# Three-layer attention kernel: both value products between the two score visits, fronts one part per tick, the context normalised on POOL

## The edit

In PE's list, the half 0 of the value products moves from the end of a unit's own tick to the next tick, beside half 1, and both stand between the two score visits (`keyed_scores` and `scores` of half 0 ahead of them, those of half 1 behind). The transposes and projections then follow in one block: the maximum, the attention output (now of unit `tick - 2`), the projection (now of unit `tick - 3`), the steps of the fronts, and at the end the transpose of the value products. The steps of a front now lie on ticks -9 to -5 before its group's first unit, where they lay on -10 to -4. ACT, DVE, POOL and the store queue have their lists in the order that goes with it. The normalisation of the context from the third group on (groups 2 and 3 of layer 0 and the four of layer 2) is now two POOL operations on 128x512, a subtraction and a multiplication, where it was four DVE operations on 128x128. The ticks of the MLP's steps are other ones too.

```diff
@@ -193,10 +193,10 @@
 
         FIRST = -6
         LAST = 57
-        UP_AT = (41, 42, 44, 44, 44, 45, 46, 46, 48, 48, 49, 50, 51, 52, 52, 53)
-        DOWN_AT = (49, 50, 51, 51, 53, 54, 55, 56)
+        UP_AT = (41, 42, 43, 44, 45, 46, 46, 47, 49, 49, 50, 50, 53, 53, 53, 53)
+        DOWN_AT = (49, 50, 51, 51, 52, 52, 54, 54)
         GELU_AT = (48, 49, 51)
-        ADD_AT = (50, 52, 52, 52, 53, 53, 53, 54)
+        ADD_AT = (50, 51, 52, 52, 53, 53, 54, 54)
         ACT_NORMS = (0,)
         FOLD_AT = (-1, 4, 6)
 
...
@@ -379,20 +379,18 @@
                 else:
                     sp.dma_start(w2[:, :, :], L1_xcond_W_mlp2.rearrange("(c p) n -> p c n", p=H)).then_inc(loaded["w2"], 16)
             for tick in range(FIRST, LAST):
-                g = attention(front(tick, -6))
+                g = attention(front(tick, -5))
                 if g is not None:
                     move_parts(g, 0, True)
-                g = attention(front(tick, -6))
+                    move_parts(g, 1, False)
+                g = attention(front(tick, -4))
                 if g is not None:
                     move_parts(g, 1, True)
-                g = attention(front(tick, -4))
-                if g is not None:
-                    move_parts(g, 1, False)
-                g = attention(front(tick, -8))
-                if g is not None:
-                    move_parts(g, 0, False)
                 if unit(tick + 2):
                     move_max(tick + 2)
+                g = attention(front(tick, -6))
+                if g is not None:
+                    move_parts(g, 0, False)
                 if 0 <= tick - FIRST - 0 < 7:
                     load_later(tick - FIRST - 0)
                 if tick == 0:
@@ -597,44 +595,43 @@
             scores(0, 0)
             scores(0, 1)
             for tick in range(FIRST, LAST):
-                if unit(tick - 1):
-                    attend(tick - 1, 1)
+                if unit(tick):
+                    keyed_scores(tick, 0)
                 if unit(tick + 3) and tick + 3 > 0:
                     scores(tick + 3, 0)
+                if unit(tick - 1):
+                    attend(tick - 1, 0)
+                    attend(tick - 1, 1)
                 if unit(tick):
-                    keyed_scores(tick, 0)
+                    keyed_scores(tick, 1)
+                if unit(tick + 3) and tick + 3 > 0:
+                    scores(tick + 3, 1)
                 if unit(tick + 2):
                     turn_max(tick + 2)
-                g = front(tick, -8, 1)
-                if g is not None and g > 1:
-                    transpose_normed(g, 1)
+                if unit(tick - 2):
+                    turn_attn(tick - 2)
+                if unit(tick - 3):
+                    project_out(tick - 3)
                 if tick == 1:
                     gates()
-                if unit(tick - 2):
-                    project_out(tick - 2)
-                g = front(tick, -9)
+                g = front(tick, -8)
                 if g is not None and g > 1:
                     transpose_normed(g, 0)
-                g = attention(front(tick, -7))
-                if g is not None:
-                    project_qk(g, 1)
-                if unit(tick - 1):
-                    turn_summed(tick - 1)
-                if unit(tick):
-                    keyed_scores(tick, 1)
                 for n in range(B // 2):
                     if DOWN_AT[n] == tick:
                         mlp_down(n // 2, n % 2)
-                if unit(tick + 3) and tick + 3 > 0:
-                    scores(tick + 3, 1)
-                g = attention(front(tick, -8))
+                g = attention(front(tick, -7))
                 if g is not None:
                     project_qk(g, 0)
-                g = attention(front(tick, -7))
+                g = front(tick, -7, 1)
+                if g is not None and g > 1:
+                    transpose_normed(g, 1)
+                g = attention(front(tick, -6))
+                if g is not None:
+                    project_qk(g, 1)
+                g = attention(front(tick, -5))
                 if g is not None:
                     project_v(g)
-                if unit(tick - 1):
-                    turn_attn(tick - 1)
                 for n in range(MLP * B // PER):
                     if UP_AT[n] == tick:
                         mlp_up(n // MLP, n % MLP)
@@ -643,8 +640,8 @@
                 for s in range(LAYERS):
                     if FOLD_AT[s] == tick:
                         fold_bias(s)
-                if unit(tick):
-                    attend(tick, 0)
+                if unit(tick - 1):
+                    turn_summed(tick - 1)
                 if -3 <= tick < 0:
                     keep_busy(10)
 
@@ -801,40 +798,38 @@
             copy_values(0)
             clear_values(1)
             for tick in range(FIRST, LAST):
+                if unit(tick):
+                    exponentials(tick, 0)
                 if unit(tick - 1):
                     copy_summed(tick - 1)
-                if unit(tick):
-                    exponentials(tick, 0)
-                g = front(tick, -9)
-                if g is not None:
-                    modulate(g, 0, True)
-                g = attention(front(tick, -7))
-                if g is not None:
-                    first_part(g, 1)
-                g = front(tick, -8, 1)
-                if g is not None:
-                    modulate(g, 1, True)
-                g = front(tick, -8, 1)
-                if g is not None:
-                    modulate(g, 1, False)
+                g = attention(front(tick, -4))
+                if g is not None:
+                    copy_values(g)
+                g = front(tick, -7)
+                if g is not None:
+                    modulate(g, 0, False)
                 if unit(tick):
                     exponentials(tick, 1)
                 if tick in GELU_AT:
                     activate_hidden(GELU_AT.index(tick))
-                g = front(tick, -10)
+                if unit(tick - 2):
+                    copy_attn_t(tick - 2)
+                g = front(tick, -9)
                 if g is not None and g > 1:
                     normalise_act(g, 0)
-                g = attention(front(tick, -8))
+                g = front(tick, -8)
+                if g is not None:
+                    modulate(g, 0, True)
+                g = attention(front(tick, -7))
                 if g is not None:
                     first_part(g, 0)
-                if unit(tick - 1):
-                    copy_attn_t(tick - 1)
-                g = attention(front(tick, -7))
-                if g is not None:
-                    copy_values(g)
-                g = front(tick, -9)
-                if g is not None:
-                    modulate(g, 0, False)
+                g = front(tick, -7, 1)
+                if g is not None:
+                    modulate(g, 1, True)
+                    modulate(g, 1, False)
+                g = attention(front(tick, -6))
+                if g is not None:
+                    first_part(g, 1)
                 if tick == -2:
                     clear_values(2)
                 for n in range(MLP * B // PER):
@@ -1041,31 +1036,31 @@
             row_max(0, 1)
             fill_stack(2)
             for tick in range(FIRST, LAST):
-                g = front(tick, -10)
+                if unit(tick - 2):
+                    divide(tick - 2)
+                if unit(tick + 3) and tick + 3 > 0:
+                    row_max(tick + 3, 0)
+                g = front(tick, -9)
                 if g is not None and g > 1:
                     norm_stats(g, 0)
                 if unit(tick + 3) and tick + 3 > 0:
-                    row_max(tick + 3, 0)
-                if unit(tick - 2):
-                    add_branch(tick - 2)
+                    row_max(tick + 3, 1)
+                if unit(tick + 2):
+                    copy_max_rows(tick + 2)
+                if unit(tick - 3):
+                    add_branch(tick - 3)
                 if tick == 1:
                     copy_gates()
-                if unit(tick + 2):
-                    copy_max_rows(tick + 2)
-                if unit(tick - 1):
-                    divide(tick - 1)
                 g = attention(front(tick, -7))
                 if g is not None:
+                    leave_rest(g, 0)
+                g = attention(front(tick, -6))
+                if g is not None:
                     leave_rest(g, 1)
-                if unit(tick + 3) and tick + 3 > 0:
-                    row_max(tick + 3, 1)
-                g = front(tick, -9, 1)
-                if g is not None and g > 1:
-                    normalise(g, 1)
                 for n in range(B // 2):
                     if ADD_AT[n] == tick:
                         add_mlp(n)
-                g = front(tick, -10, 1)
+                g = front(tick, -9, 1)
                 if g is not None and g > 1:
```

(138 more changed lines are left out.)

4 lines of the change are left out of this document (1 added, 3 removed).

## The computation

```python
# layer 0 (cross): x = x + attend(ada_ln(x) Wq, ada_ln(ctx) Wkv) Wp
# layer 1 (self):  x = x + gate_a * attend(qkv(modulate(ln(x)))) W_proj
# layer 2 (cross): x = x + attend(ln(x) W_qc, ln(ctx) W_kvc) W_cproj
# MLP:             x = x + gate_m * (gelu(modulate(ln(x)) W1 + b1) W2 + b2)
attn_w = softmax(einsum('bhqd,bhkd->bhqk', q, k) * scale)      # each layer
attn_out = einsum('bhqk,bhkd->bqhd', attn_w, v)
```

## The kernel as it stood

| | before |
|---|---|
| median of 3 runs | 290.88 us (288.31 to 292.39) |
| profiled execution, its own time | 290.73 us |
| its span in the profile | 288.9 us |
| PE busy | 245.2 us (85%) |
| DVE busy | 218.6 us (76%) |
| ACT busy | 216.0 us (75%) |
| POOL busy | 136.2 us (47%) |
| chain that ended last | PE 41%, ACT 20%, DVE 12%, issue 12%, POOL 7%, DMA 4% |

### Its profile

The page is one execution under the profiler, slowest core; times in us unless marked ns, Lnnn a source line. Parts: engine busy times, 40 slices in busy tenths (PEclk is TensorE's granted clock), DMA queues, the critical chain, the costliest instruction groups (busy, mean ns, idle before and its releaser), DMA issues.

```text
span 288.9 us, 10146 instructions
## 1 busy us (share of the span) xinstructions
PE 245.2 (85%) x3817; PEld 171.5 (59%) x3817; DVE 218.6 (76%) x456; ACT 216.0 (75%) x399; POOL 136.2 (47%) x286
## 2 busy tenths in 40 slices
PE   1837668998899888998999899998999798888995
PEld 1523445766667566575666666676666465555865
DVE  7887786997878878888889999898997777312323
ACT  5317277896978869789788887888879688899940
POOL 8350723835446154473765838557276163430500
PEclk9985999999999999999999999999999999999999
DMA  6085975543445435453234423334223200000112
GB/s 199 13 191 139 232 149 146 149 113 90 129 120 145 122 82 133 113 136 85 67 108 106 121 58 84 103 96 115 58 74 100 58 5 6 3 2 0 36 51 60
DMA packets 34223, 27.44 MB, mean 95 GB/s; under 512 B 4904, under 2 KB 33920, under 8 KB 34176
## 3 DMA queue, kind: packets, MB, share of 16 engines
q1 hardware_dynamic: 32678, 25.54, 34.2%
q10 hardware_dynamic: 1498, 1.26, 1.8%
HBM read 6.46 MB, written 1.06 MB: 26 GB/s over the span
## 4 chain that ended last, share of the span: by engine, by line
PE 41%; ACT 20%; DVE 12%; issue 12%; POOL 7%; DMA 4%; SPq 1%; ACTq 1%; POOLq 0%; DVEq 0%
PE all_ps L473 8%; PE all_ps L538 6%; ACT probs L751 6%; ACT normed L717 5%; PE keyed_ps L524 5%; POOL parts L1144 4%; PE score_ps L499 4%; PE all_ps L585 4%; PE all_ps L574 3%; PE all_ps L559 3%; DVE rest L934 3%; DVE neg_max L942 3%; ACT parts L731 2%; DVE normed L919 2%; PE all_ps L463 2%
## 5 line engine op out<-in xcount | busy, mean ns | idle before, releaser
L942 DVE TENSOR_REDUCE neg_max<-score_ps 128x8 f32<-128x1024 f32 x96 | 117.3, 1222 | 19.5 <-PE score_ps L499 18.6
L751 ACT ACTIVATE probs<-keyed_ps 128x1024 f32<-128x1024 f32 x96 | 98.4, 1025 | 21.3 <-PE keyed_ps L524 16.8
L538 PE MATMUL all_ps<-probs,values 128*32 128x128 f32 x1536 | 54.6, 277 | 0.8 <-ACT probs L751 0.5
L538 PEld LDWEIGHTS all_ps<-probs,values 128*32 128x32 f32 x1536 | 37.9, 109 | 17.5 <-issue 8.6
L524 PE MATMUL keyed_ps<-stack_q,stack_k 64*128 64x128 bf16 x768 | 37.9, 217 | 8.0 <-ACT probs L751 6.1
L499 PE MATMUL score_ps<-stack_k,stack_q 62*128 62x128 bf16 x768 | 38.2, 219 | 5.3 <-issue 2.5
L1129 POOL CAST max_parts<-neg_max 128x16 bf16<-128x16 f32 x48 | 9.9, 206 | 65.2 <-DVE neg_max L942 65.2
L524 PEld LDWEIGHTS keyed_ps<-stack_q,stack_k 64*128 64x128 bf16 x768 | 23.5, 94 | 18.7 <-ACT probs L751 14.2
L499 PEld LDWEIGHTS score_ps<-stack_k,stack_q 62*128 62x128 bf16 x768 | 23.9, 95 | 15.8 <-issue 10.4
L1112 POOL TENSOR_TENSOR rstd<-var_eps,minus_half 128x4 f32<-128x4 f32 x24 | 24.4, 1017 | 18.2 <-DVE var_eps L907 18.0
L473 PE MATMUL all_ps<-normed_t,w_qk 128*128 128x512 f32 x48 | 28.9, 696 | 0.0
(11 more groups left out here) (112 smaller groups left out, 404.0 us busy)
## 6 DMA issues: line engine op xcount, KB each, us to landing
stack_q<-parts SPq DMA_DIRECT2D x72, 128.0 KB, 2.5
stack_k<-parts SPq DMA_DIRECT2D x66, 128.0 KB, 2.9
gate<-gate_d SPq DMA_DIRECT2D x16, 128.0 KB, 3.2
stack_q<-max_rows SPq DMA_DIRECT2D x96, 4.0 KB
xs<-in_x_dram SPq DMA_DIRECT2D x4, 256.0 KB, 3.2
cs<-in_ctx_dram SPq DMA_DIRECT2D x4, 256.0 KB, 4.3
out_dram<-xs SPq DMA_DIRECT2D x8, 128.0 KB, 1.8
stack_k<-parts ACTq DMA_DIRECT2D x6, 128.0 KB, 3.2
```

The lines of the kernel that those rows point to most:

```text
L538: mm = pe.matmul(ps[QUAD * a:QUAD * (a + 1), c * T:(c + 1) * T], values[:, u // PER % STACKS, u % PER * PAIRS + CP * c + a, 2 * e:2 * e + ...
L751: act.activation(probs[:, n % 3, :], keyed_ps[:, :, :].rearrange("t e n -> t (e n)"), ACT.Exp, scale=float(D) ** -0.5).then_inc(probs_read ...
L942: dve.tensor_reduce(neg_max[:, u % 2, :, CP * c:CP * (c + 1)], score_ps[:, :, :].rearrange("t e (a k) -> t e a k", k=T), AX.X, ALU.max, ne ...
```

## Forecast, written ahead of the run

The prediction took PE to bound the kernel where the change acts. From 290.9 us it took 9.5 us of PE's waits and added 1.5 us for the entry to the MLP: 282.9 us, range 275.5 to 291.5 us.

## Timing with the edit

The edit cost 23.9% of the run time.

| | before | after |
|---|---|---|
| median | 290.6 us (288.31 to 292.39) | 361.18 us (357.0 to 363.62) |
| ratio | | 1.2386, 95% interval 1.2233 to 1.2539 |
| profiled execution, its own time | 290.73 us | 363.62 us |
| its span in the profile | 288.9 us | 361.8 us |
| PE busy | 245.2 us | 265.1 us |

The account below looks back on a forecast made before the run.

Parts of the forecast that it names:

- the sum itself, 290.9 - 9.5 + 1.5: Whole kernel: 290.9 us before, less 9.5 us of PE's waits, plus 1.5 us for the longer tail, gives 282.9 us.
- the rival of 297 us: Compact fronts overfill DVE and POOL; late key parts delay scores about 1 us in 11 groups; slower by over 2%: 0.13.
- PE bounds the kernel where the change acts: Middle stretch: PE is busy 28.4 of 30 us at full clock, DVE 27.5, ACT 24.6, POOL 18.2.
- PE waits ... 11.8 us in 40 ticks, two thirds of it won: PE's ticks: waits of 0.3 us a tick, about 14 us over 48, which the new order covers; 9.5 us won.
- the four waits: PE waits for exponentials 3.6 us, split maximum 3.4, copied attention output 2.4, divided one 2.4; all covered by the new order.
- the cost of changing between kinds of matmul: On PE: a cost that the waits don't show and the change can take; no size given.
- DVE isn't the bound, so I count nothing: Normalisation leaving DVE, 24 operations of 354 ns, 8.5 us: no gain counted alone; POOL has 12 of 30 us free.
- The result that reaches `xs` a tick later: Entry to the MLP: a unit's later result lengthens it, some extra latency shows, a loss of 1.5 us.

## Afterwards

### Why the prediction was wrong

The forecast was 282.9 us with a range of 275.5 to 291.5 us; the kernel takes 361.18 us, 24% more than before (290.6 us).

**The step that failed** is the sum itself, 290.9 - 9.5 + 1.5. It took 9.5 us of PE's waits as won, and it had no term for the new place of the stores of q and k, through which every group has to pass; that path stood only in the rival of 297 us, at 1 us a group.

**The main cause: all stores of a group of four batches were packed on one serial queue just ahead of their deadline.** The queue issues a store or a move in about 0.62 us, whatever engine waits. A group has 12 stores of q and k parts and 8 moves of maxima, 20 x 0.62 = 12.4 us of a period of 18.0 us, and the first 16 ticks add a gate copy each. Before, the stores lay on steps -8, -6 and -4 ahead of the group's first unit. The change put them on -6, -5 and -4, and the first scores come at -3. So the last stores have the step that they had, and the front's steps end at -4 and not at -5 as the change was described; what was lost is the lead of the others, which now stand directly ahead of the last. From the copy of a maximum to these scores the chain of waits ran for 15.8 us through this queue and the landing of its transfers, where two ticks of 4.5 us were planned. With nothing but the new store order put into the old kernel the time was 336.3 us, 46.0 us above it, so this order is enough for most of the 70.6 us. With two in three stores left out of the changed kernel it was 316.55 us, 44.6 us less, so the length of the burst is needed. With the copy of the maximum, which starts each burst, moved ahead of one row maximum, the time fell by 15.1 us; with the stores ahead of the maximum's move, by 25.1 us.

**Why 1 us a group became four.** The prediction named this way to a slower time ("late key parts then hold up the scores by about 1 us in each of 11 groups", 297 us) and mis-sized it. Its own terms don't give 297 us either: with nothing won they are 290.9 + 11 + 1.5 = 303.4 us. With the new store order alone the cost was 46.0 us, 4.2 us in each of 11 groups. Two things make it up. The stalls are longer: 25.7 us in ten groups of the changed kernel, up to 3.6 us each. And PE's clock falls behind them: behind a stall of 3.6 us the granted clock was 0.50 (1.2 GHz) for 5.3 us, with eight score matmuls taking 0.61 us where they take 0.40 us at 2.4 GHz. PE's busy time rose by 19.9 us for the same 3817 matmuls, and with two in three stores left out it was back at 247.1 us, 1.9 us above the kernel before. The Trainium skill's page "TensorE: Matmul & The Clock Gate", in "What's actually happening", has the idle engine at 1.2 GHz and the busy one at 2.4 GHz; the trace agrees, with 0.50 and 1.00. The queue can't work ahead in a stall, as its next job is a maximum that needs PE to go on. It waited 108.2 us for such copies, 21.8 us before; but with two in three stores left out it waited 119.2 us and no stall was left, so this wait is no cost of its own.

**"PE bounds the kernel where the change acts"** held before, with 28.4 of 30 us busy. It was then used as if it went on to hold. The store queue is no row among the engines' busy times, and its load was not added up.

**"PE waits ... 11.8 us in 40 ticks, two thirds of it won", 9.5 us.** This step failed: the waits were not won, they grew. Of the four waits, those for the copied and the divided attention output (2.4 us each) are gone and that for the split maximum fell from 3.4 to 0.9 us. The one for the exponentials grew from 3.6 to 9.9 us (over 180 us of the old kernel and 240 us of the new one). Ahead of the exponentials the chain now has POOL's inverse root (1.02 us) and ACT's normalisation (0.86 us), and ACT stood 19.6 us for POOL's results ahead of that normalisation, 4.6 us before; no run moved this alone. New waits came: 13.4 us for the row maximum and 7.7 us for the copied maximum. The first of these follows from steps that now stand one behind the other: the projection to q or k, ACT's first part of it, DVE's remainder, the next row maximum. With two in three stores left out and the remainders moved a tick later the time was 305.52 us, against 316.55 us without that move, and the wait fell from 12.7 to 0.4 us, though 9.3 us came in its place for a bank of the ring that the remainder holds longer. Even there the last scores start at 249.8 us, 6.7 us behind the kernel before, so the expected gain in the ticks was seen in no run. Whether the value products' new place, with enough lead for the fronts, would pay is open: no run separated it from the lead that it takes away. The prediction also named the cost of changing between kinds of matmul and gave it no term; with the stalls gone PE's busy time was 247.1 us, against 245.2 us before, so no gain from it shows.

**"DVE isn't the bound, so I count nothing" for the normalisation that moves to POOL** held. With it back on DVE the changed kernel took 360.38 us, against 361.18 us, the same within the intervals.

**The result that reaches `xs` a tick later, 1.5 us for the entry to the MLP,** was too small. In the changed kernel the part behind the last scores is 52.9 us and was 45.8 us. The stretches behind the last scores, first of the kernel before, then of the changed one (start and end, length, then busy us and instructions of PE, its weight loads, DVE, ACT and POOL, granted clock, DMA share, GB/s):

```profile
243.30:269.00 25.70, 22.24 (x251) 13.69 (x250) 7.46 (x24) 23.26 (x44) 8.52 (x16) 1.00 0.01 2
269.00:288.90 19.90, 16.44 (x117) 13.62 (x115) 5.95 (x14) 8.12 (x17) 2.20 (x2) 1.00 0.19 54
```

```profile
309.10:335.00 25.90, 20.10 (x241) 14.27 (x241) 6.81 (x22) 22.28 (x43) 6.41 (x12) 0.87 0.01 2
335.00:361.80 26.80, 20.98 (x135) 16.26 (x134) 7.84 (x20) 10.74 (x20) 4.09 (x5) 1.00 0.14 40
```

Behind 335.0 us the changed kernel still has 21.0 us of matmuls to do, 4.5 us more than the old one had at about the same distance from its last scores (269.0 us). The first stretch has PE idle for 5.8 us where it was 3.5 us, and a granted clock of 0.87. All runs with the changed PE order end about 53 to 54 us after their last scores; the old kernel with only the new store order ends 45.8 us after them. So these 7 us belong to the rest of the change, that is to the later results or the MLP's new ticks, and not to the stores. Which of the two, no run tells.

**In sum**, 70.6 us is mostly the store queue with the clock it costs (44.6 us by leaving stores out, 46.0 us by its order alone), 17.8 us ahead of the last scores that stay with two in three stores left out, of which moving the remainders got back 11.0 us, and 7 to 8 us behind the last scores. What makes up the other 7 us ahead of them is not shown.

### What to carry to other kernels

A queue that issues transfers is an engine: add up its issue time for one period, with everything that shares it, and compare what lies between a transfer's earliest start and its consumer with the ticks that remain. When steps of a software pipeline are drawn together, check first the lead of whatever goes through memory, since here a late batch stalled all engines, was followed by the lower matmul clock, and held up the queue's own next job. Spread such batches, or put moves that a fast loop needs where no burst stands ahead of them.

### What the runs showed of the hardware

A store of parts, 128 KB, took a median of 0.60 us of the issuing queue, and the small move of a maximum, 4 KB, a median of 0.62 us: between these two the count loads the queue and not the size. Not every transfer costs the same: most gate copies, 128 KB too, took 0.40 us, and 10 of the changed kernel's 138 stores of parts took 0.75 to 2.25 us, for a reason that the trace doesn't give. The landing was 2.7 to 2.8 us for the large ones and 1.81 us for the small. The Trainium skill's page "DMA: Bandwidth & Descriptors", in "Issuing engines are not separate DMA queues", calls the time on the sequencer to start a DMA "usually small relative to the DMA itself". Here it was 0.60 us beside a landing of 2.7 us for one transfer, and with 12 of them packed ahead of one deadline it was the limit.

On POOL the two 128x512 float32 operations of the new normalisation took 1046 and 1041 ns, 12.5 us in all for six groups, in place of 24 operations of 354 ns (8.5 us) on DVE in the kernel before.
